# Cross-attention scores computed a second time with keys on the partitions, in a fused decoder layer

## The edit

Stage a keeps its cross scores with queries on partitions, but only their negated maximum is used: it is written, split in two parts, into two spare rows of `xq_pad`, whose partners in `xk_pad` are one. In the next slot, stage c transposes the four tiles of `xq_pad` again (they now hold the maximum), and four products, one for each key head, with the 32 rows of that head as contraction, give scores with keys on partitions, less the maximum. One 512-wide exponential for each head writes `xprobT`, so the 16 transposes and the four copies behind them are gone. ScalarE copies the transposed k out of PSUM to `xkS` ahead of the last cross maximum, and VectorE spreads it to `xkT` from there. The order of the banks is changed throughout. A one-time matmul at slot 1 finds the sequences without any allowed key.

```diff
         ring = SlotRing(sem, {
-            "c.PT0": 0, "f.XT": 4, "c.PT1": 3, "c.PT2": 6, "k.S0": 1, "k.S1": 2, "f.Q0": 6, "a.T": 0, "c.PT3": 4, "f.Q1": 5,
-            "k.S2": 3, "k.S3": 0, "a.QKV": 4, "k.PT0": 6, "f.Q2": 1, "c.OT": 5, "f.Q3": 2, "f.Q4": 4, "k.PT1": 3, "c.O": 0,
-            "f.Q5": 5, "k.PT2": 2, "a.QT": 1, "a.KT": 3, "c.T": 4, "f.T0": 6, "k.PT3": 0, "c.Y": 5, "k.OT0": 4, "a.S0": 5,
-            "f.T1": 3, "a.S1": 2, "k.OT1": 1, "f.T2": 4, "f.T3": 0, "a.S2": 6, "a.S3": 1, "c.XT": 3, "k.Y": 5, "c.R": 2,})
+            "f.XT": 5, "k.S0": 2, "k.S1": 0, "c.QT": 1, "f.Q0": 4, "a.T": 5, "f.Q1": 6, "k.S2": 3, "k.S3": 1, "c.ST0": 5,
+            "c.ST1": 0, "c.ST2": 2, "c.ST3": 4, "a.QKV": 6, "k.PT0": 5, "f.Q2": 0, "f.Q3": 2, "c.OT": 6, "f.Q4": 4, "k.PT1": 3,
+            "c.O": 5, "f.Q5": 1, "k.PT2": 4, "a.QT": 0, "a.KT": 6, "c.T": 2, "f.T0": 5, "k.PT3": 3, "c.Y": 1, "k.OT0": 2,
+            "a.S0": 4, "f.T1": 6, "a.S1": 1, "k.OT1": 0, "f.T2": 3, "f.T3": 4, "a.S2": 5, "a.S3": 2, "c.XT": 1, "k.Y": 6,
+            "c.R": 3,})
...
# ScalarE
-            def xexp_fill(s, b, n):
-                name = f"a.S{n}"
-                act.wait_ge(xmaxed, 4 * b + n + 1)
-                for g in range(XG):
-                    last = nc.scalar.activation(xprob[:, n, g, :], bank(name)[:, g * S:(g + 1) * S], ACT.Exp,
-                                                bias=xmax[:, n, g:g + 1])
-                last.then_inc(ring.drained[ring.bank(name)], 1)
+            def xexp(s, g):
+                name = f"c.ST{g}"
+                filled(act, s, name)
+                nc.scalar.activation(xprobT[:, g].rearrange("p c s -> p (c s)"), bank(name), ACT.Exp)\
+                    .then_inc(ring.drained[ring.bank(name)], 1)
...
             def slot(s, p, f, k, a, c):
-                if on(c):
-                    copy(s, "c.PT2", xprobT[:, 2].rearrange("p j s -> p (j s)"))
                 if on(f):
                     filled(act, s, "f.XT")
                     nc.scalar.activation(xT_hi[:], bank("f.XT", S), ACT.Copy).then_inc(x_hi_ready, 1)
                 if on(c):
-                    copy(s, "c.PT1", xprobT[:, 1].rearrange("p j s -> p (j s)"))
+                    copy(s, "c.QT", xqS[:].rearrange("p c s -> p (c s)"))
...
+                if on(k):
+                    exp_fill(s, k, 0)
                 if on(f):
                     q_copy(s, 0)
                 if on(k):
-                    exp_fill(s, k, 0)
                     exp_fill(s, k, 1)
                 if on(f):
                     q_copy(s, 1)
+                if on(c):
+                    for g in range(XG):
+                        xexp(s, g)
...
                 if on(a):
+                    copy(s, "a.KT", xkS[:], n=S)
                     copy(s, "a.QT", xqT[:].rearrange("p c s -> p (c s)"))
...
-                if on(a):
-                    xexp_fill(s, a, 0)
...
# VectorE
             def cross_k(s):
-                filled(dve, s, "a.KT")
-                nc.vector.tensor_tensor(xkT[:], bank("a.KT", S)[:, None, :].broadcast_to([128, XG, S]),
-                                        gsel[:, :, None].broadcast_to([128, XG, S]), ALU.mult)\
-                    .then_inc(ring.drained[ring.bank("a.KT")], 1)
+                drained(dve, s, "a.KT")
+                nc.vector.tensor_tensor(xkT[:], xkS[:, None, :].bitcast(F32).broadcast_to([128, XG, S]),
+                                        gsel_s[:, :, None].broadcast_to([128, XG, S]), ALU.mult).then_inc(xkt_ready, 1)
+
+            def cross_shift(s, b):
+                for n in range(GRP):
+                    drained(dve, s, f"a.S{n}")
+                nc.vector.tensor_copy(xq_shift[:, :, :, 0], xmax[:]).then_inc(xshift_hi, 1)
+                dve.wait_ge(xshift_hi, b + 1)
+                nc.vector.tensor_tensor(xq_shift[:, :, :, 1], xmax[:], xq_shift[:, :, :, 0].bitcast(F32), ALU.subtract)\
+                    .then_inc(xshift_ready, 1)
...
-                if on(c):
-                    copy(s, "c.PT0", xprobT[:, 0].rearrange("p j s -> p (j s)"))
...
-                if on(c):
-                    copy(s, "c.PT3", xprobT[:, 3].rearrange("p j s -> p (j s)"))
...
-                if on(a):
-                    scores_max(s, "a.S3", xmax[:, 3, :], xmaxed)
                 if on(f):
                     copy(s, "f.T2", kT[p][:, 0:4, :].rearrange("p c s -> p (c s)"))
+                if on(a):
+                    cross_max(s, 3)
+                    cross_shift(s, a)
...
# TensorE
-                def xprob_transpose(n):
-                    drained(pe, s - 1, f"a.S{n}")
-                    dst = free(f"c.PT{n}")
+                def xq_again():
+                    pe.wait_ge(xshift_ready, c + 1)
+                    dst = free("c.QT")
+                    for j in range(GRP):
+                        last = transpose(dst[:, j * S:(j + 1) * S], xq_pad[:, j].bitcast(F32))
+                    done("c.QT", last)
+
+                def key_scores():
+                    drained(pe, s, "c.QT")
+                    drained(pe, s - 1, "a.KT")
+                    dst = [free(f"c.ST{g}") for g in range(XG)]
                     for g in range(XG):
-                        last = transpose(dst[:, g * S:(g + 1) * S], xprob[:, n, g, :])
-                    done(f"c.PT{n}", last)
+                        rows = slice(32 * g, 32 * g + 32)
+                        done(f"c.ST{g}", nc.tensor.matmul(dst[g], xkS[rows, :], xqS[rows].rearrange("p c s -> p (c s)"),
+                                                          start=True, stop=True))
...
-                if on(c):
-                    xprob_transpose(0)
                 if on(f):
                     x_transpose()
-                if on(c):
-                    xprob_transpose(1)
-                    xprob_transpose(2)
                 if on(k):
                     scores(0)
+                if on(c):
+                    xq_again()
                 if on(f):
                     qkv(0)
                 if on(a):
                     xc_transpose()
-                if on(c):
-                    xprob_transpose(3)
                 if on(f):
                     qkv(1)
                 if on(k):
                     scores(1)
+                if on(c):
+                    key_scores()
                 if on(a):
                     xqkv()
                 if on(k):
                     prob_transpose(0)
                 if on(f):
                     qkv(2)
+                if on(f):
+                    qkv(3)
                 if on(c):
                     xpv()
                 if on(f):
-                    qkv(3)
                     qkv(4)
```

More of the change, by code:

```diff
@@ L186, in attention_phase @@
         xmax = sb("xmax", [128, GRP, XG])
-        xprob = sb("xprob", [128, GRP, XG, S])
-        xprobT = sb("xprobT", [128, GRP, XG, S])
+        xqS = sb("xqS", [128, GRP, S], F32R)
+        xkS = sb("xkS", [128, S], F32R)
+        gsel_s = sb("gsel_s", [128, XG])
+        held_rows = sb("held_rows", [128, XG + 2])
+        kp_f = sb("kp_f", [128, B])
+        xprobT = sb("xprobT", [128, XG, GRP, S])
         xoT = sb("xoT", [128, GRP, S])
@@ L203, in attention_phase @@
         xq_parts = xq_pad[:].rearrange("p c (g r) -> p (c g) r", g=XG)[:, :, 0:3 * (XK + 1)].rearrange("p h (a k) -> p h a k", a=3)
+        xq_shift = xq_pad[:].rearrange("p c (g r) -> p c g r", g=XG)[:, :, :, 3 * (XK + 1):3 * (XK + 1) + 2]
+        xk_shift = xk_pad[:].rearrange("p (g r) -> p g r", g=XG)[:, :, 3 * (XK + 1):3 * (XK + 1) + 2]
         xk_parts = xk_pad[:].rearrange("p (g r) -> p g r", g=XG)[:, :, 0:3 * (XK + 1)].rearrange("p g (a k) -> p g a k", a=3)
         ring = SlotRing(sem, {
[4 rows of a table removed]
[4 rows of a table added]
+            "c.R": 3,})
         w_loaded = sem("w_loaded")
@@ L242, in attention_phase @@
         xlo_ready = sem("xlo_ready")
-        xmaxed = sem("xmaxed")
+        xkt_ready = sem("xkt_ready")
+        xshift_hi = sem("xshift_hi")
+        xshift_ready = sem("xshift_ready")
+        setup_step = sem("setup_step")
+        any_made = sem("any_made")
         xrec_ready = sem("xrec_ready")
@@ L352, in _ @@
             nc.gpsimd.memset(xq_pad[:].bitcast(F32), 0.0)
-            nc.gpsimd.memset(xk_pad[:].bitcast(F32), 0.0)
+            nc.gpsimd.memset(xk_pad[:].bitcast(F32), 0.0).then_inc(const_ready, 1)
             for p in range(2):
                 nc.gpsimd.memset(xv[p][:], 0.0).then_inc(const_ready, 1)
-            pool.wait_ge(const_ready, 2)
+            pool.wait_ge(const_ready, 3)
+            nc.gpsimd.memset(xk_shift.bitcast(F32), 1.0).then_inc(const_ready, 1)
             for p in range(2):
@@ L530, in slot @@
                     copy(s, "k.OT0", oT[:, 0:4, :].rearrange("p c s -> p (c s)"))
-                if on(a):
-                    xexp_fill(s, a, 0)
                 if on(k):
                     copy(s, "k.OT1", oT[:, 4:8, :].rearrange("p c s -> p (c s)"))
-                if on(a):
-                    xexp_fill(s, a, 1)
```

(78 more changed lines are left out.)

## The computation

```python
Q = rope((query @ w_q).reshape(B, Tq, 16, 8)); K = rope((ctx @ w_k).reshape(B, Tkv, 4, 8))
K, V = repeat(K, 4), repeat(V, 4)
scores = einsum('bhqd,bhkd->bhqk', Q, K) / sqrt(8)
scores = where(kv_mask & query_mask, scores, finfo.min)
out = einsum('bhqk,bhkd->bhqd', softmax(scores), V) @ w_out
```

## Where the time went without the edit

| | |
|---|---|
| median of 3 runs | 1008.89 us (1006.95 to 1008.98) |
| profiled execution | 1010.39 us, span 1008.6 us |
| TensorE busy | 878.4 us (87%) |
| VectorE busy | 734.4 us (73%) |
| ScalarE busy | 686.3 us (68%) |
| GpSimd busy | 567.6 us (56%) |
| 16 exponentials of cross scores a sequence (L466) | 145.2 us in 512 activations, mean 423 ns |
| TensorE clock granted, 100 to 500 us | 1.00 |

### One profiled run, no edit

One profiled execution on the slowest core, in us unless ns is written; L12 is line 12 of the kernel. 1 busy time (PEld: TensorE's weight loads), 2 busy tenths in 40 slices (PEclk: granted clock), 3 DMA queues, 4 the chain that ended last, 5 costly groups with the idle time before them and its releaser, 6 DMA issues. The chain is left out here.

```text
span 1008.6 us, 23051 instructions
## 1 busy us (share of the span) xinstructions
PE 878.4 (87%) x6662; PEld 683.3 (68%) x6694; DVE 734.4 (73%) x2148; ACT 686.3 (68%) x2423; POOL 567.6 (56%) x862
## 2 busy tenths in 40 slices
PE   4999999999999999999999986999987476999830
PEld 3777777777777777777777665777764355777620
DVE  3578888888888888888887788788875346555655
ACT  3788888888888887888887774888883133555410
POOL 5665545556555445566655553888862033777371
PEclk9999999999999999999999998999996689999975
DMA  4990000000000000000000000000000500142223
GB/s 126 249 101 9 10 8 8 10 8 10 10 8 8 8 8 10 8 8 13 9 9 9 9 10 6 28 26 28 22 23 17 129 24 22 53 137 96 71 90 114
DMA packets 63299, 39.17 MB, mean 39 GB/s; under 512 B 15904, under 2 KB 60192, under 8 KB 63232
## 3 DMA queue, kind: packets, MB, share of 16 engines
q1 hardware_dynamic: 58688, 28.89, 12.7%
q0 software_dynamic: 4544, 9.45, 2.8%
HBM read 21.51 MB, written 16.81 MB: 38 GB/s over the span
## 5 line engine op out<-in xcount | busy, mean ns | idle before, releaser
L458 ACT ACTIVATE prob<-ps,negmax 128x128 f32<-128x128 f32 x512 | 181.7, 412 | 11.2 <-DVE negmax L577 11.2
L378 POOL TENSOR_TENSOR prob<-prob,recip 128x512 f32<-128x512 f32 x128 | 136.9, 1078 | 44.0 <-DVE recip L582 43.9
L466 ACT ACTIVATE xprob<-ps,xmax 128x128 f32<-128x128 f32 x512 | 145.2, 423 | 20.3 <-DVE xmax L577 20.3
L387 POOL TENSOR_TENSOR qk_sin<-qk,sin_sb 128x128 f32<-128x128 f32 x256 | 115.7, 473 | 59.2 <-ACT qk L445 58.8
L458 ACT ACTIVATION_READ_ACCUMULATOR prob<-ps,negmax 128x1 f32 x512 | 129.3, 253 | 0.0
L1471 POOL DMA_INDIRECT answered<-ysb,goes_to x78 | 76.4, 980 | 70.6 <-DVE ysb L1553 54.9
L577 DVE TENSOR_REDUCE xmax<-ps 128x4 f32<-128x512 f32 x128 | 87.2, 688 | 33.2 <-PE ps L866 32.9
L445 ACT ACTIVATE qk<-ps 128x512 f32<-128x512 f32 x128 | 74.2, 607 | 50.5 <-PE ps L783 50.5
L393 POOL TENSOR_TENSOR qk<-qk_cos,qk_sin 128x256 f32<-128x256 f32 x128 | 94.7, 741 | 19.7 <-DVE qk_cos L586 19.7
L402 POOL TENSOR_TENSOR ve<-mv,eps 128x1 f32<-128x1 f32 x64 | 12.2, 191 | 159.1 <-DVE mv L600 158.8
L577 DVE TENSOR_REDUCE negmax<-ps 128x4 f32<-128x512 f32 x128 | 84.8, 684 | 19.2 <-PE ps L807 19.0
(11 more groups left out here) (204 smaller groups left out, 2252.4 us busy)
## 6 DMA issues: line engine op xcount, KB each, us to landing
xg<-placed SPq DMA_DIRECT2D x8, 528.0 KB, 6.2
yq<-answered SPq DMA_DIRECT2D x8, 512.0 KB, 4.0
placed<-blank_x SPq DMA_DIRECT2D x1, 3008.0 KB, 24.6
xf<-in_x SPq DMA_DIRECT2D x32, 64.0 KB, 1.9
xres<-in_x SPq DMA_DIRECT2D x32, 64.0 KB
cx<-in_ctx SPq DMA_DIRECT2D x32, 64.0 KB, 1.8
out_y<-yo SPq DMA_DIRECT2D x8, 256.0 KB, 2.4
placed<-blank_x SPq DMA_DIRECT2D x1, 1984.0 KB, 23.2
```

The source lines that it names most:

```text
L378: nc.gpsimd.tensor_tensor(prob[:, n], prob[:, n], recip[:, n, :, None].broadcast_to([128, 4, S]), ALU.mult).then_inc(normed, 1)
L387: last = nc.gpsimd.tensor_tensor(sines[:, :, side, :], part[:, :, 1 - side, :], table, ALU.mult)
L458: last = nc.scalar.activation(prob[:, n, j, :], bank(name)[:, j * S:(j + 1) * S], ACT.Exp, bias=negmax[:, n, j:j + 1], accum_out=sums[:, n ...
L466: last = nc.scalar.activation(xprob[:, n, g, :], bank(name)[:, g * S:(g + 1) * S], ACT.Exp, bias=xmax[:, n, g:g + 1])
```

## Forecast, written ahead of the run

The prediction took TensorE to bound the batch loop, but ScalarE's chain to cross_hi to lengthen each slot: 2.0 + 0.5 - 0.65 - 0.7 = 1.15 us, times 32 is 37 us, giving 1046 us, range 992 to 1070.

## Measured

Run time went up by 6.7%.

The kernel after the change took 1076.27 us (median of 8 runs, 1072.77 to 1077.54) against 1008.51 us before it (8 runs beside them): ratio 1.0668, 95% interval 1.0651 to 1.0686, so 67.8 us slower. The profiled executions span 1075.6 and 1008.6 us.

The account below looks back on a forecast made before the run.

Parts of the forecast that it names:

- TensorE saves 0.5 to 1.0 us a slot: On TensorE, 16 transposes go (2.0 us) and four transposes and four 32-row products come: 0.5 to 1.0 us less a slot.
- The four exponentials push ScalarE's writing of the cross q and k (cross_hi) back by 2.0 us: On ScalarE, four 512-wide exponentials of 0.50 us each between second and third self fill delay xq_pad by 2.0 us.
- Moving the copy of Q0 behind the first self fill gives back 0.65 us: In ScalarE's chain to cross_hi, placing the Q0 copy after the first self fill gives back up to 0.65 us a slot.
- TensorE waits about 1 us for the bank of the second self scores: At the key scores, TensorE waits for the bank until its fill ends, about 1 us of the time it saved.
- Slack of 0.7 us on VectorE between cross_hi and VectorE's part of the same work (cross_lo): On VectorE between cross_hi and cross_lo, slack gives back some 0.7 us of the delay a slot.
- The shift costs 0.5 us at the slot's end: At the end of the slot, the two shift operations add 0.5 us.
- The strongest way to the other side: Self scores start earlier, ScalarE runs ahead, TensorE's saved 0.9 us a slot comes through: 980 us; faster had chance 0.30.

## Looking back

### Why the prediction was right in direction and wrong in size

The forecast was 1046 us, in a range of 992 to 1070; the change made the kernel 67.8 us slower, from 1008.5 to 1076.3 us. **The main cause** is that TensorE can no longer go on behind the second self scores of a slot: its next products write a bank that ScalarE drains only with the second self fill, the exponentials of those scores (or, by the new bank order, with the copy of Q1 behind it), and TensorE runs its products in the order of the program. It stood still 1.45 us there in every slot, where the only listed wait of this part of the slot, at the transposes behind the cross projections, had been 0.3 us before, and the four exponentials on ScalarE lengthened the way from that point. Taken apart in three steps: without the key-side products and their exponentials the kernel took 1045.0 us; with the bank of the cross projections freed too 1029.4 us; with the copy of Q0 back ahead of the first self fill too 1007.8 us, the time before. The steps are worth 31, 16 and 22 us, each on top of the one before. No run kept the products and exponentials with both hindrances gone, so how the loss divides between the stop and the exponentials stays open; the second and third step, 37 us, were gained with the exponentials already left out.

- **TensorE saves 0.5 to 1.0 us a slot.** Right, and a little more: transposes of some 1.9 us go, and 0.41 us (463.00 to 463.41, the four second transposes) and 0.43 us (468.65 to 469.08, the key scores) come, 1.1 us less by the starts of the groups (the slot before took 22.5 us, not the 22.3 of the forecast). None of it reached the end. As the slot still grew from 22.5 to 24.4 us, TensorE's stops grew by 3.0 us. The trace lists waits of 2.5 us a slot after the change and 0.3 us before, 2.2 us more; the other 0.8 us lies in short gaps that are not listed, and was not taken apart. The four 32-row products did overlap: on four groups of 32 rows they kept TensorE for 0.43 us, where one 512-column product of 128 rows takes 0.23 us from start to start. The Trainium skill, TensorEngine Tiling (Array Packing), Key Properties, says that different tiles can load weights and multiply in parallel; by that rule, the trace agrees.
- **The four exponentials push ScalarE's writing of the cross q and k (cross_hi) back by 2.0 us.** Right as a duration: 1.93 us (469.17 to 471.10). A wait of 0.36 us for their products came with it. Four copies of this length put into the kernel before at this place lengthened its slot by 1.1 us and cost 30 us in all, of the 37 us that the forecast gave to the whole change. So time taken from ScalarE at this place costs the slot even without the stop of TensorE.
- **Moving the copy of Q0 behind the first self fill gives back 0.65 us.** This step failed, in sign. It fits the kernel before: there VectorE had the self maximum at 448.13, ahead of the product of Q0, for which ScalarE waited 1.16 us until 448.30, so the copy did hold up the fill (by 0.50 us from start to start; 0.65 is the length of such a copy, not what it holds). In the changed kernel the order is turned round: the product of Q0 ends at 464.36, and the maximum, begun late, only at 464.90. VectorE's maximum before (first line) and after (second), and TensorE's last product of Q0 after:

```profile
447.45 0.68 DVE L577 TENSOR_REDUCE negmax<-ps 128x4 f32<-128x512 f32 x1
464.22 0.68 DVE L593 TENSOR_REDUCE negmax<-ps 128x4 f32<-128x512 f32 x1
463.96 0.40 PE L813 MATMUL ps<-w_hi,xT_hi 128*128 128x512 f32 x1
```

The copy would have fitted into the 0.64 us that ScalarE now idles ahead of the first fill; behind that fill it adds 0.48 us to the chain. With the copy put back alone the changed kernel took 1052.0 us instead of 1076.3, and a steady slot 24.0 us instead of 24.4. The forecast's sum was 2.0 us (exponentials) + 0.5 (shift) - 0.65 (this copy) - 0.7 (slack) = 1.15 us a slot; with this term as a cost of 0.4 us it is 2.2 us, where the slot grew by 1.9.
- **TensorE waits about 1 us for the bank of the second self scores.** Seen, at 1.45 us, but the step failed in effect: it was told as a piece of the time saved and left out of the sum. It delays the projections, the cross product and its copy, hence cross_lo, by a path of its own. With exponentials of 16 columns instead of 512 the kernel still took 1053.0 us; with the key scores freed from that bank, the copy of Q1 ahead of the second self fill and the exponentials whole it took 1045.8 us.
- **Slack of 0.7 us on VectorE between cross_hi and VectorE's part of the same work (cross_lo).** It was 0.83 us in the slot before (455.82 to 456.65). Not all of it was to be had: 0.33 us was left after the change (474.56 to 474.89), as copies that wait for TensorE stand there.
- **The shift costs 0.5 us at the slot's end.** Its two operations took VectorE 0.42 us (461.29 to 461.71). TensorE waited for VectorE behind it in every second slot, 4.4 us over 8 times, 0.3 us a slot. With the shift in place, but without the key scores and their exponentials, and with the stop freed and the copy of Q0 in front, the kernel took 1007.8 us, so the shift isn't the main cost. That kernel has 1.5 us less TensorE work a slot than the one before and a slot of 22.8 us against 22.5, so the rest of the change does cost something; it was not separated.
- **What the prediction didn't have at all** is the clock. Five of twenty steady slots ran part of their work at half clock and took 1.6 us more each, 8 of the 44.7 us that these slots lost. Over the whole execution the mean granted clock fell from 0.944 to 0.927; what the low clock cost outside these slots was not separated.
- **The strongest way to the other side**, ScalarE running ahead since the self scores start earlier, didn't come. The first fill began 0.76 us earlier, counted from the router's product that ends the slot before (444.10 and 461.00), but it waits for the self maximum, and that stands in VectorE's order behind a step of the layer norm, for which VectorE idled 0.72 us until GpSimd had its reciprocal deviation (463.70).

So the direction came from the right chain, and the size was lost mainly on one term with the wrong sign and one wait left out of the sum. Giving the projections a bank drained long before, in the kernel without the key scores, made 1045.0 us into 1029.4 us. The Trainium skill, Perfetto Trace Analysis, Optimizing Tensor Performance, says that independent groups of products "should rotate through different PSUM banks so the ACT/DVE evacuation of one overlaps the next group's matmuls"; by that rule, the runs agree.

Left open, beside the division named above: the 9.1 us of the last three slots and the 2.3 us of the feed-forward were not taken apart.

### What to carry to other kernels

When several engines each run a fixed order and share banks, ask of every instruction put into the busiest engine's queue which bank it writes and which instruction of the other engine drains it; a bank drained late stops all that follows, and removing the instruction can merely hand the stop to the next one with such a bank. A copy that stands where its engine waits anyway is almost free, and the same copy one place later is in the chain; but which wait comes there must be asked of the changed kernel, as the change can turn the order of two waits round. Work saved on a bound engine counts only if its waits stay where they were: here some 1.1 us a slot was saved and some 3 us of stops came.

### What the runs showed of the hardware that was not expected

- The granted clock fell to half for 3.4 us at a time in a kernel whose longest pause of TensorE was about 1.5 us: in 5 of 20 steady slots after the change, 2 with thin exponentials (same pause of 1.46 us), 8 with the projections ahead of the key scores (pauses of 1.15 and 0.49 us), 4 without the key scores (1.76 us). In the twenty slots none fell with a pause of 0.96 us, with one split in 0.46 and 0.71 us, or with one of 1.4 us at the transposes of the probabilities. Behind these slots the clock did fall in the kernel that had paused 0.96 us, once the pause was 1.32 us (products of 512 columns from 551.2 us on), and in the one with 1.4 us, after a pause of 1.53 us (588.19 us). In the slot looked at closely the clock fell 2 us behind the pause, but the same pause in the slots beside it had no such effect; what picks the slot is not settled.
- Four activations of 512 columns took 1.93 us, and four of 16 columns from the same banks 0.37 us (406.94 to 407.31), 0.09 us each.
- Two orders of one 512-wide copy on an engine that was only 57% busy changed the whole kernel by 24 us, some 8 of them through slots at the lower clock.
